# A transformer-like block on eight cores: order of the calls and PSUM banks laid out anew

**Trace summary.** The page is one execution under the profiler, slowest core; times in us unless marked ns, Lnnn a source line. Parts: engine busy times, 40 slices in busy tenths (PEclk is TensorE's granted clock), DMA queues, the critical chain, the costliest instruction groups (busy, mean ns, idle before and its releaser), DMA issues.

```text
span 146.0 us, 2689 instructions; the slowest of 8 cores (142.9 to 146.0 us)
## 1 busy us (share of the span) xinstructions
PE 128.4 (88%) x938; PEld 94.5 (65%) x938; DVE 92.1 (63%) x317; ACT 59.5 (41%) x169; POOL 81.8 (56%) x120
## 2 busy tenths in 40 slices
PE   6978589996669876789999999999999999999950
PEld 2354188644228654579999988887777576699940
DVE  2655780059865799787999949985477314743601
ACT  4033239970622343528464531454632124336220
POOL 0540000382792358972758897920499949497911
PEclk9999999999965999999999999999999999999996
DMA  5899991000000000000000000000000000010201
GB/s 90 219 175 318 347 314 44 4 0 7 0 2 0 0 2 4 0 0 0 2 4 0 0 0 0 0 4 2 0 0 0 0 0 4 0 38 0 72 0 36
DMA packets 2717, 6.17 MB, mean 42 GB/s; under 512 B 272, under 2 KB 1296, under 8 KB 2704
## 3 DMA queue, kind: packets, MB, share of 16 engines
q1 hardware_dynamic: 2704, 6.01, 14.6%
HBM read 5.49 MB, written 0.52 MB: 41 GB/s over the span
## 4 chain that ended last, share of the span: by engine, by line
PE 67%; DVE 11%; DMA 7%; POOL 3%; SPq 3%; ACT 3%; issue 2%; POOLq 1%; DVEq 0%; ACTq 0%
PE bank L946 17%; PE bank L907 9%; PE bank L910 9%; PE bank L908 9%; DMA mats_sb<-mats 7%; PE bank L500 3%; PE bank L560 3%; DVE den L591 2%; DVE xres L314 2%; PE bank L322 2%; PE bank L521 2%; PE bank L960 1%; ACT qphi L567 1%; PE bank L583 1%; PE bank L525 1%
## 5 line engine op out<-in xcount | busy, mean ns | idle before, releaser
L924 DVE TENSOR_TENSOR kphi<-bank,wg_st 128x256 f32<-128x256 f32 (+3 forms) x42 | 21.1, 508 | 18.8 <-PE bank L910 10.4
L933 POOL TENSOR_TENSOR kphi<-kphi,wu_st 128x256 f32<-128x256 f32 (+1 forms) x33 | 29.5, 918 | 3.8 <-ACT wu_st L873 2.3
L916 ACT ACTIVATE wg_st<-bank 128x256 f32<-128x256 f32 (+3 forms) x42 | 19.1, 455 | 29.1 <-PE bank L910 28.3
L946 PE MATMUL bank<-kphi,wd_sb 128*128 128x256 f32 (+3 forms) x84 | 29.2, 450 | 0.0
L907 PE MATMUL bank<-xh,wg_lo 128*128 128x256 f32 (+3 forms) x42 | 18.1, 430 | 0.0
L907 PE MATMUL bank<-xh,wu_lo 128*128 128x256 f32 (+3 forms) x42 | 17.0, 404 | 0.0
L946 PEld LDWEIGHTS bank<-kphi,wd_sb 128*128 128x128 f32 (+1 forms) x84 | 14.3, 190 | 3.1 <-issue 1.4
L409 POOL TENSOR_TENSOR wg_lo<-wg_st,wg_hi 128x440 fp32r<-128x440 f32 x4 | 4.4, 1131 | 17.0 <-ACT wg_hi L403 17.0
L827 POOL TENSOR_TENSOR ew<-euler,ew 128x16 f32<-128x16 f32 x4 | 11.6, 2901 | 3.8 <-DVE ew L820 3.8
L910 PE MATMUL bank<-xl,wg_hi 128*128 128x256 f32 (+3 forms) x42 | 13.5, 321 | 0.0
L908 PE MATMUL bank<-xh,wu_hi 128*128 128x256 f32 (+3 forms) x42 | 13.4, 319 | 0.0
(11 more groups left out here) (162 smaller groups left out, 276.4 us busy)
## 6 DMA issues: line engine op xcount, KB each, us to landing
cos_sin<-rope SPq DMA_DIRECT2D x2, 512.0 KB, 9.7
wd_sb<-wd SPq DMA_DIRECT2D x1, 896.0 KB, 14.4
wg_st<-wg SPq DMA_DIRECT2D x1, 880.0 KB, 11.8
wu_st<-wu SPq DMA_DIRECT2D x1, 880.0 KB, 13.0
xres<-x SPq DMA_DIRECT2D x4, 128.0 KB, 3.8
out<-xres SPq DMA_DIRECT2D x4, 128.0 KB, 1.7
wqkv_sb<-wqkv SPq DMA_DIRECT2D x1, 320.0 KB, 5.0
mats_sb<-mats SPq DMA_DIRECT2D x1, 320.0 KB, 10.2
```

The costliest lines, as they stand in the source:

```text
L916: act.activation(sil[0:m, n % SIL_RING, 0:x_wide(b)], banks[hidden_bank(b, k, 0)][0:m, 0:x_wide(b)], ACT.Silu).then_inc(x_sil, 1)
L924: dve.tensor_tensor(gc[0:m, n % GU_RING, 0:x_wide(b)], banks[hidden_bank(b, k, 1)][0:m, 0:x_wide(b)], sil[0:m, n % SIL_RING, 0:x_wide(b)], ...
L933: pool.tensor_tensor(z, z, cw[:, x_cols(b)], ALU.mult).then_inc(x_gc, 1)
L946: pe.matmul(banks[Y_BANK][:, 0:x_wide(b)], wd_sb[0:m, j, :], gc[0:m, n % GU_RING, 0:x_wide(b)], start=(k == 0), stop=(k == NJ - 1)).then_i ...
```

**Old kernel.**

| what | before |
|---|---|
| time, median of 3 runs | 146.81 us (146.42 to 147.85) |
| the profiled execution: its own time | 147.81 us |
| its span on the slowest core, 5 (all cores) | 146.0 us (142.9 to 146.0) |
| busy on core 5: TensorE | 128.4 us (88%) |
| VectorE | 92.1 us (63%) |
| GpSimd | 81.8 us (56%) |
| ScalarE | 59.5 us (41%) |
| TensorE idle of core 5, from 0 to 60 us by the windows | 11.4 us |

**Reference program.**

```python
x = L0_attn_x                                    # (8, 1024, 128) float32
x = x + layernorm(attn(layernorm(x)))            # block a
x = x + layernorm(mix(layernorm(x)))             # block b
x = x + layernorm(recurrence(layernorm(x)))      # block c
x = x + layernorm(experts(layernorm(x)))         # router r, experts x

# a: 16 heads of 8 channels
q, k, v = split(x @ w_qkv.T); q, k = rope(q), rope(k)
phi = lambda t: exp(features(t) - sum(t * t) / 2) / sqrt(32)     # 32 features
out = (phi(q) @ (phi(k).T @ v)) / max(phi(q) @ sum(phi(k)), EPS) @ w_out.T
# b: xr, xk mix each token with the one before it
out = sigmoid(xr @ W_r.T) * (square(relu(xk @ W_k.T)) @ W_v.T)
# c: h[t] = sigmoid(u[t] @ Wl.T + bl) * h[t-1] + u[t] @ Wb.T
out = H @ Wc.T + u * Dp
# experts: top 2 of 8 by softmax weights, 176 hidden columns each, all computed
g = silu(x @ w_gate) * (x @ w_up)
y = combine * (g @ w_down) + shared_expert(x)
```

**Patch.** No instruction is added, removed or altered. The calls of the five engines stand in another order, and 57 of the 90 entries in the tables of PSUM banks are changed. [...] The start of the program and the attention are shown; the lists of the later stages are permuted in the same manner.

```diff
@@ -73,29 +73,29 @@
 HIDDEN_BANKS = (4, 5, 6)
 Y_BANK = 7
 BANK_A = {
-    ("lin", 0, 0): 4, ("lin", 0, 1): 7, ("swap", 0, 0): 5, ("swap", 0, 1): 3, ("t", 0): 3, ("v", 0): 5,
-    ("lin", 1, 0): 1, ("lin", 1, 1): 7, ("swap", 1, 0): 2, ("swap", 1, 1): 0, ("t", 1): 1, ("v", 1): 0,
...
-    ("qf", 1, 0): 3, ("qf", 1, 1): 0, ("qf", 1, 2): 7, ("qf", 1, 3): 5,
-    ("dn", 0): 3, ("num", 0): 0, ("dn", 1): 6, ("num", 1): 1, ("dn", 2): 3, ("num", 2): 0, ("dn", 3): 4, ("num", 3): 6,
...
-    ("tr", 0): 5, ("tr", 1): 3, ("tr", 2): 2, ("tr", 3): 2,
-    ("lg", 0): 2, ("lg", 1): 0, ("lg", 2): 2, ("lg", 3): 2,
...
@@ -1118,13 +1118,13 @@
             a_transpose_pe(pe, 0)
             sorf_second_pe(pe)
             a_swapped_pe(pe, 0, KEYS)
+            a_linear_pe(pe, 0, QUERIES)
+            a_transpose_pe(pe, 1)
             a_values_pe(pe, 0)
-            a_transpose_pe(pe, 1)
             a_linear_pe(pe, 0, KEYS)
-            a_linear_pe(pe, 0, QUERIES)
-            a_swapped_pe(pe, 1, KEYS)
             a_swapped_pe(pe, 0, QUERIES)
             a_linear_pe(pe, 1, KEYS)
+            a_swapped_pe(pe, 1, KEYS)
             a_keys_pe(pe, 0)
             a_values_pe(pe, 1)
             a_keys_pe(pe, 1)
...
@@ -1150,31 +1150,31 @@
             b_key_pe(pe, 0)
             b_gate_pe(pe, 0)
             b_value_pe(pe, 0)
-            a_out_pe(pe, 2)
             a_heads_pe(pe, 3)
             b_transpose_pe(pe, 1)
+            a_out_pe(pe, 2)
             b_key_pe(pe, 1)
             a_out_pe(pe, 3)
             b_gate_pe(pe, 1)
...
-            a_values_act(act, 0)
             a_squares_act(act, 0, KEYS)
             a_xt_act(act, 1)
+            a_values_act(act, 0)
             a_squares_act(act, 0, QUERIES)
             a_squares_act(act, 1, KEYS)
+            split_hi_act(act, 0, 3)
             a_keys_act(act, 0, 0)
             a_keys_act(act, 0, 1)
             a_keys_act(act, 0, 2)
             split_hi_act(act, 1, 3)
             a_keys_act(act, 0, 3)
-            split_hi_act(act, 0, 3)
             a_values_act(act, 1)
             a_keys_act(act, 1, 0)
             a_keys_act(act, 1, 1)
-            split_hi_act(act, 0, 1)
             split_hi_act(act, 1, 0)
             a_keys_act(act, 1, 2)
+            split_hi_act(act, 0, 1)
+            split_hi_act(act, 0, 0)
             a_keys_act(act, 1, 3)
-            split_hi_act(act, 0, 0)
+            split_hi_act(act, 1, 1)
+            split_hi_act(act, 1, 2)
             split_hi_act(act, 0, 2)
             a_queries_act(act, 0, 0)
-            split_hi_act(act, 1, 1)
             a_queries_act(act, 0, 1)
             a_queries_act(act, 0, 2)
+            a_queries_act(act, 0, 3)
             a_squares_act(act, 1, QUERIES)
-            a_queries_act(act, 0, 3)
-            split_hi_act(act, 1, 2)
             a_squares_out_act(act, 0)
             a_queries_act(act, 1, 0)
             a_queries_act(act, 1, 1)
             a_queries_act(act, 1, 2)
+            a_queries_act(act, 1, 3)
             a_squares_out_act(act, 1)
-            a_queries_act(act, 1, 3)
             b_xt_act(act, 0)
             b_relu_act(act, 0)
...
@@ -1374,87 +1374,87 @@
             a_squares_out_act(act, 3)
             b_gate_act(act, 1)
             c_xt_act(act, 0)
+            silu_table_act(act)
             c_gates_act(act, 0)
             b_xt_act(act, 2)
+            b_relu_act(act, 2)
...
@@ -1471,15 +1471,16 @@
             a_in_dve(dve, 3)
             sorf_scales_dve(dve)
             a_sin_dve(dve, 0, KEYS)
+            a_cos_dve(dve, 0, QUERIES)
             a_cos_dve(dve, 0, KEYS)
+            a_rope_dve(dve, 0, KEYS)
+            a_sin_dve(dve, 0, QUERIES)
+            rec_weights_dve(dve)
+            a_rope_dve(dve, 0, QUERIES)
+            a_sin_dve(dve, 1, KEYS)
+            a_cos_dve(dve, 1, KEYS)
+            a_rope_dve(dve, 1, KEYS)
             centre_outputs_dve(dve)
-            a_rope_dve(dve, 0, KEYS)
-            a_cos_dve(dve, 0, QUERIES)
-            a_cos_dve(dve, 1, KEYS)
-            a_sin_dve(dve, 1, KEYS)
-            a_sin_dve(dve, 0, QUERIES)
-            a_rope_dve(dve, 1, KEYS)
-            a_rope_dve(dve, 0, QUERIES)
             a_state_mask_dve(dve)
             a_state_dve(dve)
...
```

More of the change, by code:

```diff
@@ L1028, in _ @@
             a_root_pool(pool, 0)
-            pool.memset(ones[:, :], 1.0).then_inc(s_ones, 1)
             a_root_pool(pool, 1)
             a_root_pool(pool, 2)
+            pool.memset(ones[:, :], 1.0).then_inc(s_ones, 1)
+            pool.memset(xs[:, 0:1], 0.0).then_inc(s_zero, 1)
             a_root_pool(pool, 3)
+            split_lo_pool(pool, 1, 3)
             split_lo_pool(pool, 0, 3)
+            pool.memset(euler[:, :], float(np.e)).then_inc(s_euler, 1)
+            mix_weights_pool(pool)
             split_lo_pool(pool, 0, 1)
             split_lo_pool(pool, 0, 0)
-            pool.memset(xs[:, 0:1], 0.0).then_inc(s_zero, 1)
-            split_lo_pool(pool, 0, 2)
-            split_lo_pool(pool, 1, 3)
             a_yroot_pool(pool, 0)
-            pool.memset(euler[:, :], float(np.e)).then_inc(s_euler, 1)
-            mix_weights_pool(pool)
+            split_lo_pool(pool, 1, 1)
+            pool.memset(hs[:, :], 0.0).then_inc(s_hs, 1)
             b_root_pool(pool, 0)
             a_yroot_pool(pool, 1)
-            split_lo_pool(pool, 1, 1)
-            pool.memset(hs[:, :], 0.0).then_inc(s_hs, 1)
             b_root_pool(pool, 1)
+            split_lo_pool(pool, 0, 2)
             b_yroot_pool(pool, 0)
@@ L1064, in _ @@
             x_weigh_pool(pool, 0, 3)
+            r_root_pool(pool, 1)
             x_weigh_pool(pool, 0, 4)
-            r_root_pool(pool, 1)
             r_root_pool(pool, 2)
@@ L1071, in _ @@
             x_weigh_pool(pool, 0, 8)
+            x_weigh_pool(pool, 0, 9)
             b_yroot_pool(pool, 3)
+            x_weigh_pool(pool, 0, 10)
             r_exp_pool(pool, 1)
-            x_weigh_pool(pool, 0, 9)
             c_root_pool(pool, 3)
-            x_weigh_pool(pool, 0, 10)
-            r_exp_pool(pool, 2)
             x_weigh_pool(pool, 0, 11)
             x_weigh_pool(pool, 0, 12)
+            r_exp_pool(pool, 2)
             x_weigh_pool(pool, 0, 13)
-            c_yroot_pool(pool, 3)
             x_weigh_pool(pool, 1, 3)
             x_weigh_pool(pool, 1, 4)
-            r_root_pool(pool, 3)
             x_weigh_pool(pool, 1, 5)
+            c_yroot_pool(pool, 3)
             x_weigh_pool(pool, 1, 6)
             x_weigh_pool(pool, 1, 7)
+            r_root_pool(pool, 3)
             x_weigh_pool(pool, 1, 8)
@@ L1161, in _ @@
             c_in_pe(pe, 0)
+            c_skip_pe(pe, 0)
             b_transpose_pe(pe, 2)
-            c_skip_pe(pe, 0)
             b_key_pe(pe, 2)
             c_out_pe(pe, 0)
+            b_transpose_pe(pe, 3)
             b_gate_pe(pe, 2)
-            b_transpose_pe(pe, 3)
             c_transpose_pe(pe, 1)
             b_value_pe(pe, 2)
+            b_gate_pe(pe, 3)
             b_key_pe(pe, 3)
-            b_gate_pe(pe, 3)
             r_transpose_pe(pe, 0)
@@ L1187, in _ @@
             x_hidden_pe(pe, 0, 4, 1)
+            c_out_pe(pe, 1)
+            x_hidden_pe(pe, 0, 5, 0)
+            x_hidden_pe(pe, 0, 5, 1)
+            c_skip_pe(pe, 2)
+            b_value_pe(pe, 3)
             x_down_pe(pe, 0, 0)
-            c_skip_pe(pe, 2)
-            x_hidden_pe(pe, 0, 5, 0)
-            c_out_pe(pe, 1)
+            x_hidden_pe(pe, 0, 6, 0)
             c_out_pe(pe, 2)
-            x_hidden_pe(pe, 0, 6, 0)
-            x_hidden_pe(pe, 0, 5, 1)
-            b_value_pe(pe, 3)
             x_hidden_pe(pe, 0, 6, 1)
@@ L1209, in _ @@
             x_down_pe(pe, 0, 4)
+            x_hidden_pe(pe, 0, 11, 0)
             r_transpose_pe(pe, 1)
-            x_hidden_pe(pe, 0, 11, 0)
+            x_hidden_pe(pe, 0, 12, 0)
             x_hidden_pe(pe, 0, 11, 1)
-            x_hidden_pe(pe, 0, 12, 0)
+            x_hidden_pe(pe, 0, 12, 1)
             x_down_pe(pe, 0, 5)
             r_transpose_pe(pe, 2)
-            x_hidden_pe(pe, 0, 12, 1)
             x_hidden_pe(pe, 0, 13, 0)
+            r_logits_pe(pe, 1)
+            x_down_pe(pe, 0, 6)
             x_hidden_pe(pe, 0, 13, 1)
-            x_down_pe(pe, 0, 6)
-            r_logits_pe(pe, 1)
             x_hidden_pe(pe, 1, 0, 0)
+            x_down_pe(pe, 0, 7)
             x_hidden_pe(pe, 1, 1, 0)
             x_hidden_pe(pe, 1, 0, 1)
-            x_down_pe(pe, 0, 7)
+            x_down_pe(pe, 0, 8)
             x_hidden_pe(pe, 1, 1, 1)
-            x_down_pe(pe, 0, 8)
             r_logits_pe(pe, 2)
@@ L1233, in _ @@
             x_hidden_pe(pe, 1, 4, 0)
-            x_down_pe(pe, 0, 10)
             x_hidden_pe(pe, 1, 4, 1)
             c_transpose_pe(pe, 3)
+            x_hidden_pe(pe, 1, 5, 0)
+            x_down_pe(pe, 0, 10)
+            x_down_pe(pe, 0, 11)
             x_hidden_pe(pe, 1, 5, 1)
+            x_down_pe(pe, 0, 12)
+            x_hidden_pe(pe, 1, 6, 0)
+            c_in_pe(pe, 3)
             r_weights_pe(pe, 1)
```

(132 more changed lines are left out.)

24 lines of the change are left out of this document (11 added, 13 removed), and 26 rows, old and new, of the table BANK.

**Effect.** Run time went down by 0.65%.

| | before | changed |
|---|---|---|
| time, median of 20 runs each | 147.21 us (146.42 to 149.49) | 146.60 us (145.52 to 148.34) |
| ratio to before | | 0.9935 (95%: 0.9906 to 0.9964) |
| span of the slowest core, profiled execution | 146.0 us | 144.4 us |
| span, mean of the eight cores | 144.24 us | 143.34 us |

A forecast was written before the change was run, and what follows sets the result against it. TensorE was held busy from about 66 to 140 us, so only that stretch's start could move: 146.8 less 0.8 (start) less 0.8 (clock), with a little more for the query chain, gives 145.0 us, range 143.0 to 147.2.

The forecast's parts named there:

- The clock step: Around 42 to 44 us, moving ScalarE work behind the last query exponential removes the 1.2 GHz stretch; counted as 0.8 us.
- gone: The slow-clock stretch at 42 to 44 us, costing about 1.4 us, is removed; given somewhat over half.
- stays: The slow-clock stretch at 42 to 44 us remains, since TensorE's idle time shrinks but does not vanish.
- its slowest one: Late weights hold ScalarE, delaying all exponentials some 1 us, and the low clock stays or reappears later (1.4 us): about 148.5 us.
- The start: the step that failed: Ahead of the key rotation: centring moved behind the rotations starts them some 1.3 us earlier; 0.8 us counted.
- a discount: ScalarE's weight conversion ahead of the first key exponentials, weights landing near 18.9 us at best; 0.8 of 1.3 us counted.
- a risk: ScalarE, in order, is held by weight conversions until late weights land, delaying all exponentials by some 1 us.
- The other exchanges count as nothing: All remaining reorderings, the PSUM banks among them, were counted as no change in time.
- The expert stage: From about 66 to 140 us TensorE is busy throughout with the same products reordered, so the stretch keeps its length.

**Why the prediction failed on the size, and where it held.**

**The main cause of the outcome.** The kernel before lost 2.5 us on six of eight cores, because TensorE fell to a granted clock of 0.50 (the 1.2 GHz level) from 40 to 47 us, after it had idled 1.74 us for the last query exponential. The change ended that fall on all cores, and in the three runs built on it: none of 32 cores had it, against 10 of 16 in the two runs with the old order around that place. Moving one ScalarE call alone, the squares of the second attention output, from ahead of that exponential to behind it, left an early fall on two cores, half as long, and gave a ratio of 0.9924 (0.9884 to 0.9964), as much as the whole change (0.9935, 0.9906 to 0.9964). Filling that idle time with products of zeros in the old order gave 0.9888 (0.9826 to 0.9950). Cores at full clock needed 28.2 us from the first attention output to the first expert product before, 28.4 with the call moved and 28.2 to 28.3 as changed: the gain is the clock's, not the 0.5 us by which the heads start earlier.

**The clock step: right in its mechanism, wrong in its size.** The prediction named that call and that fall. It priced the fall at 1.4 us by comparing the spans of a core that fell (144.4 us) and one that did not (142.9). But the latter had begun its key products 1.5 us later (18.6 against 17.1 us), which hid part of the cost; between the same two instructions the cost is 2.5 us. It then weighed "gone" against "stays". What happened is a third case, which it had only in its slowest one: the fall came back later. In the changed kernel three of eight cores fell at 52 to 61 us and lost 1.6 to 1.9 us there. The mean core won 1.2 us in this stretch, but the time is that of the slowest core, and that was again one that fell (144.4 us). With products of zeros put into the later idle places of the changed kernel no core fell, all took 28.2 to 28.3 us, and the ratio was 0.9913 (0.9881 to 0.9945), which the interval does not tell from the change's own.

The Trainium skill ("TensorE: Matmul & The Clock Gate", Part 1: The HAM clock gate) says that the monitor which grants the clock runs free and is not restarted with a kernel, so that where the change of clock comes varies between executions. The trace agrees as far as it goes: cores 0 and 1 of the changed kernel run the same list 0.2 us apart with the same idle times, and core 0 falls at 54 us while core 1 keeps 1.00 there.

**The start: the step that failed.** The prediction gave 0.8 us to moving the centring of the output matrices from ahead of the key rotation, as TensorE waited for VectorE there. It read one core, the slowest, whose matrices landed late and where TensorE waited 1.96 us; on the others VectorE had no idle time for the matrices. On six of the eight cores TensorE lost nothing to VectorE: its first key product followed its own last projection within 0.05 us, and in the changed kernel it does so on all eight. The first key product began at 17.95 us, mean of eight cores, and 17.79 before; the first head product at 30.99 and 31.19, a difference within the scatter (31.2 to 31.6 us in three executions with the same lists). With the centring moved alone, in the kernel before, the rotation came 0.9 us sooner on VectorE, but the first head product came at 31.29 us and the ratio was 0.9981 (0.9927 to 1.0035). On three cores of that run ScalarE stood 0.6 to 1.7 us for expert weights still on their way, which the prediction had as a discount and as a risk; in the profiled execution of the changed kernel no core shows that wait.

What goes with a late start is a fall of the clock that the prediction did not look for. Over the 64 core traces of all eight kernels, the 19 cores that stood at 0.50 for 6.8 us between 7 and 16 us began their key products at 18.6 to 19.7 us, and the 23 that did not fall there at 16.6 to 18.6 us, on average 1.6 us earlier. No run changes that stretch alone, so that the fall is the cause is not shown.

**"The other exchanges count as nothing": wrong.** The stretch from the first heads to the first output product grew from 3.14 to 3.69 us on the mean core, by 0.5 to 0.6 us on every one. In the changed kernel VectorE pauses 0.45 us there between the first reciprocal and its multiplication. With two small VectorE instructions, the scalings of the recurrence's weights, put back behind that place, 3.2 to 3.3 us were left. TensorE's new order in the channel mixing cut both ways. With the old order there put back into the changed kernel, the stretch to the experts took 28.7 us instead of 28.3 on undisturbed cores, and the ratio was 0.9975 (0.9940 to 1.0011). But late falls stood at 0.50 for 6.8 us in the two traces with the new order that had one, and for 3.4 us in the four with the old order.

**The expert stage: right.** It is bound by TensorE and took 73.5 us from its first product to its last down product, 73.6 before, though every list and many banks in it were new.

So of the forecast 1.8 us (146.8 to 145.0) the start brought nothing beyond its scatter; the clock brought 1.2 us on the mean core, and the first heads took 0.55 back. The measured medians are 147.21 and 146.60 us. The forecast gain of 1.8 us came out as 0.6 us by the medians and about 1 us by the ratio; that 146.60 us still lies within the predicted range owes to the range's width, which reaches up to the time before. What stays open is why the changed kernel has no early fall at all and the single moved call leaves two cores of eight.

**What to carry to other kernels.**

Price a stage by the time between two instructions on each core, not by whole spans: cores that start late hide what the others lose. Where the time is that of the slowest of eight cores, a loss that strikes now these and now those of them is only gone when none has it; ending one fall of the clock is worth little while the list has the next sparse stretch behind it, and a few products of zeros in an idle place show what the clock is worth before anything is moved. Before a wait is taken from one engine, see on every core whether the next engine waits for it: here TensorE did on two of eight. And look at the clock of the start as well, where a late core need not be one whose loads are late.

**What the runs showed of the hardware that was not expected.**

TensorE's clock fell although no single idle time ahead of it was above 1.74 us (early) or 1.39 us (late), in stretches where several waits of 0.2 to 1.7 us stand between short products. The same waits did not make it fall on every core: two of eight kept 1.00 before, five as changed. Seven products of zeros, 128x512, in the longest wait kept it at 1.00 on all eight cores through the early stretch; two of them fell late.

A fall costs by how long it lasts and by where it comes. One of 6.8 us cost its core 2.5 us early and 1.6 to 1.9 us late; late ones of 3.4 us cost 0.3 to 1.1 us in four other runs.

VectorE stood 0.45 us between a reciprocal and the multiplication that reads it on every core of the changed kernel, with no row to wait for; with two small instructions moved from ahead of that place to behind it the pause there was 0.05 us, and it stood behind the multiplication instead. The traces do not say what the engine does there.
